# Routing scores of the mixture layer held in PSUM, their parts placed ahead of the output's low part

### Which function is being tuned?

```python
scores = jax.nn.sigmoid(xf @ gate_w.T)                 # 16 experts
original_scores = scores
scores = scores + expert_bias
sg = scores.reshape(T, G, E // G)                      # 4 groups of 4
group_scores = sg.max(axis=-1)
_, gidx = jax.lax.top_k(group_scores, TOPK_G)          # 2 groups
masked = jnp.where(gmask[:, :, None], sg, -jnp.inf).reshape(T, E)
_, idx = jax.lax.top_k(masked, TOPK)                   # 4 experts
w = jnp.take_along_axis(original_scores, idx, axis=1)
w = w / jnp.sum(w, axis=-1, keepdims=True)
...
y = jnp.einsum('teh,ehd,te->td', h, w2, cw)
```

### What does the change do?

The scores, the biased scores, the masked scores and the group maxima move from SBUF to the free half of the bank AO; the two comparisons read one side from a new SBUF copy; and each part of the routing stands ahead of the output's low part instead of behind the values' low part.

```diff
--- before.py
+++ after.py
@@ -1195,8 +1195,12 @@
 
         wg32, wg = sb("wg32", [P, DC, E], F32), sb("wg", [P, 2, DC, E], F16)
         bias = sb("bias", [P, E], F32)
-        score, biased_s, masked = (sb(n, [P, NO, E], F32) for n in ("score", "biased", "masked"))
-        gmax, grank, gsel = (sb(n, [P, NO, G], F32) for n in ("gmax", "grank", "gsel"))
+        SCORES = AO[:, OWN + NO * E:OWN + 2 * NO * E]
+        score, biased_s, masked = (
+            AO[:, OWN + k * NO * E:OWN + (k + 1) * NO * E].rearrange("p (t e) -> p t e", t=NO) for k in (1, 2, 3))
+        gmax = AO[:, OWN + 4 * NO * E:OWN + 4 * NO * E + NO * G].rearrange("p (t g) -> p t g", t=NO)
+        gmax_copy, masked_copy = sb("gmax_copy", [P, NO, G], F32), sb("masked_copy", [P, NO, E], F32)
+        grank, gsel = (sb(n, [P, NO, G], F32) for n in ("grank", "gsel"))
         gcmp, geq = sb("gcmp", [P, NO, G, G], F16), sb("geq", [P, NO, G, G], F16)
         ecmp, eeq = sb("ecmp", [P, NO, E, E], F16), sb("eeq", [P, NO, E, E], F16)
         lower_g, lower_e = sb("lower_g", [P, G, G], F16), sb("lower_e", [P, E, E], F16)
@@ -1447,7 +1451,7 @@
                     if n == LOGITS_STEP:
 
                         act.wait_ge(logits_done, 1)
-                        act.activation(score[:, :, :].rearrange("p t e -> p (t e)"), LOGITS, ACT.Tanh,
+                        act.activation(SCORES, LOGITS, ACT.Tanh,
                                        scale=0.5).then_inc(tanh_done, 1)
                     if n + 3 < NI:
                         high(n + 3, 0)
@@ -1540,6 +1544,8 @@
 
                 def output_lo(n):
                     dve.wait_ge(ao_hi, n + 1)
+                    if n > LOGITS_STEP:
+                        route(n - LOGITS_STEP - 1)
                     dve.scalar_tensor_tensor(out=at[:, n % 2, 1, :], in0=AO[:, 0:OWN], scalar=bv[:, n:n + 1],
                                              in1=at[:, n % 2, 0, :], op0=ALU.add, op1=ALU.subtract).then_inc(ao_lo, 1)
 
@@ -1547,8 +1553,9 @@
                 sel_e = gsel[:, :, :].rearrange("p t (g a) -> p t g a", a=1).broadcast_to([P, NO, G, EG])
 
 
-                def before(value, n, cmp_, eq):
-                    mine_ = value.rearrange("p t (e a) -> p t e a", a=1).broadcast_to([P, NO, n, n])
+                def before(value, copy, n, cmp_, eq):
+                    do(dve.tensor_copy(copy, value))
+                    mine_ = copy.rearrange("p t (e a) -> p t e a", a=1).broadcast_to([P, NO, n, n])
                     other = value.rearrange("p t (a e) -> p t a e", a=1).broadcast_to([P, NO, n, n])
                     do(dve.tensor_tensor(cmp_[:, :, :, :], other, mine_, ALU.is_gt))
                     do(dve.tensor_tensor(eq[:, :, :, :], other, mine_, ALU.is_equal))
@@ -1571,7 +1578,7 @@
                         do(dve.tensor_reduce(gmax[:, :, :], by_group(biased_s[:, :, :]), axis=AX.X, op=ALU.max))
                     if part == 1:
 
-                        before(gmax[:, :, :], G, gcmp, geq)
+                        before(gmax[:, :, :], gmax_copy[:, :, :], G, gcmp, geq)
                         ranks(G, lower_g, gcmp, geq, grank[:, :, :])
                         do(dve.tensor_scalar(gsel[:, :, :], grank[:, :, :], TOPK_G - 0.5, None, ALU.is_lt))
                     if part == 2:
@@ -1581,7 +1588,7 @@
                         do(dve.tensor_tensor(by_group(masked[:, :, :]), by_group(masked[:, :, :]), sel_e, ALU.add))
                     if part == 3:
                         dve.wait_ge(g_lo, 2)
-                        before(masked[:, :, :], E, ecmp, eeq)
+                        before(masked[:, :, :], masked_copy[:, :, :], E, ecmp, eeq)
                     if part == 4:
                         ranks(E, lower_e, ecmp, eeq, rank[:, :, :])
                     if part == 5:
@@ -1625,8 +1632,6 @@
                         output_lo(n)
                     if 0 <= n + 1 < NI:
                         low(n + 1, 2)
-                    if n > LOGITS_STEP:
-                        route(n - LOGITS_STEP - 1)
 
 
 def mixture(nc, A, xT, xo, x_own, zeros, experts, pieces, stored, psum):
```

### Where does the old version spend its time?

One profiled execution on the slowest core, in us unless ns is written; L12 is line 12 of the kernel. 1 busy time (PEld: TensorE's weight loads), 2 busy tenths in 40 slices (PEclk: granted clock), 3 DMA queues, 4 the chain that ended last, 5 costly groups with the idle time before them and its releaser, 6 DMA issues. The chain is left out here.

```text
span 384.6 us, 7355 instructions; the slowest of 8 cores (379.1 to 384.6 us)
## 1 busy us (share of the span) xinstructions
PE 319.7 (83%) x2767; PEld 211.8 (55%) x2767; DVE 310.6 (81%) x639; ACT 211.0 (55%) x368; POOL 192.3 (50%) x116
## 2 busy tenths in 40 slices
PE   6765479888798979999779997778778969999994
PEld 2331125444254445564358785556556858777883
DVE  5485966999989857878888799999999882988864
ACT  4372374596546757654477664445556852555321
POOL 6318457387448555712465563344544563667000
PEclk9895558999599999999999999998989999999999
DMA  7657650000002011300413211123122342352000
GB/s 191 191 126 247 159 235 2 2 3 0 2 0 106 6 58 56 113 0 2 144 44 100 79 56 57 55 61 91 77 87 86 97 156 85 95 162 95 2 2 27
DMA packets 15919, 30.36 MB, mean 79 GB/s; under 512 B 2137, under 2 KB 11227, under 8 KB 15884
## 3 DMA queue, kind: packets, MB, share of 16 engines
q1 hardware_dynamic: 15884, 29.89, 25.0%
HBM read 28.02 MB, written 1.84 MB: 78 GB/s over the span
## 5 line engine op out<-in xcount | busy, mean ns | idle before, releaser
L1249 POOL TENSOR_TENSOR a_pn<-a_ex,a_pn 128x768 f16<-128x768 f32 x16 | 26.3, 1642 | 60.5 <-DVE a_pn L1532 60.5
L86 PE MATMUL bank<-s_xT,b_wffn 128*128 128x512 f16 x192 | 51.5, 411 | 4.8 <-DVE b_g L990 4.8
L539 POOL TENSOR_TENSOR b_pT<-b_ex,b_pT 128x1280 f16<-128x1280 f32 x16 | 43.2, 2700 | 14.9 <-ACT b_pT L389 14.9
L1135 POOL TENSOR_TENSOR s_w<-s_stage_pieces,s_w 128x1600 f16<-128x1600 f32 (+2 forms) x13 | 39.6, 3049 | 15.2 <-ACT s_w L1126 14.6
L86 PE MATMUL bank<-s_wv,s_xT 128*128 128x128 f16 x384 | 26.3, 230 | 14.7 <-DVE a_qq L1505 14.7
L802 ACT ACTIVATE b_ex<-bank 128x512 f32<-128x512 f32 (+1 forms) x48 | 21.7, 527 | 29.7 <-PE bank L599 27.5
L377 POOL TENSOR_TENSOR b_hT<-b_gp,b_hT 128x512 f16<-128x512 f32 x15 | 21.2, 1412 | 30.7 <-ACT b_hT L808 30.7
L86 PE MATMUL bank<-s_xo,s_w 128*128 128x256 f16 x300 | 35.2, 273 | 0.0
L86 PEld LDWEIGHTS bank<-s_wv,s_xT 128*128 128x128 f16 x384 | 23.9, 103 | 16.2 <-DVE a_qq L1505 15.9
L86 PEld LDWEIGHTS bank<-s_xT,b_wffn 128*128 128x128 f16 x192 | 17.9, 103 | 25.9 <-DVE b_g L990 5.7
L1432 ACT ACTIVATE a_ex<-bank,a_nbias 128x512 f32<-128x512 f32 (+1 forms) x32 | 18.5, 579 | 24.8 <-DVE a_nbias L1520 23.5
(11 more groups left out here) (227 smaller groups left out, 782.8 us busy)
## 6 DMA issues: line engine op xcount, KB each, us to landing
s_stage_pieces<-in_w SPq DMA_DIRECT2D x8, 800.0 KB, 4.3
fp_codes<-in_codes SPq DMA_DIRECT2D x6, 512.0 KB, 8.1
fp_scales<-in_scales SPq DMA_DIRECT2D x6, 512.0 KB, 9.0
s_stage_pieces<-in_w SPq DMA_DIRECT2D x4, 768.0 KB, 5.1
b_stage<-in_wqk SPq DMA_DIRECT2D x4, 512.0 KB, 3.7
s_stage_pieces<-in_wo SPq DMA_DIRECT2D x4, 512.0 KB, 3.4
s_stage_pieces<-in_wqk SPq DMA_DIRECT2D x4, 512.0 KB, 4.1
qk_stacks<-b_raw SPq DMA_DIRECT2D x12, 128.0 KB
```

The costliest lines, as they stand in the source:

```text
L86: mm = pe.matmul(out, lhs[c][a], rhs[c][b], start=start and c == 0 and i == 0, stop=stop and c == n - 1 and i == 2, skip_group_check=True)
L539: pool.tensor_tensor(pT[:, h % 2, 1, :], ex[:, h % 2, :], pT[:, h % 2, 0, :], ALU.subtract).then_inc(p_lo, 1)
L1135: eng.tensor_tensor(lo, full, hi, ALU.subtract).then_inc(self.lo_done, 1)
L1249: pool.tensor_tensor(pn[:, n % 2, 1, :], ex[:, n % 2, :], pn[:, n % 2, 0, :], ALU.subtract).then_inc(pn_lo, 1)
```

### What were the times without the change?

| what | value |
|---|---|
| time, median of 2 runs | 385.11 us (384.31 to 385.91) |
| the profiled execution's own time | 386.37 us |
| its span (slowest core; all: 379.1 to 384.6) | 384.6 us |
| VectorE busy, whole span | 310.6 us (81%) |
| TensorE busy, whole span | 319.7 us (83%) |
| start of the output's low part, turns 2 to 10 | 219.81, 226.60, 235.53, 245.09, 254.21, 263.86, 273.72, 283.94, 293.79 |
| VectorE busy, 236 to 248 us | 11.57 of 12 us |
| TensorE busy, 236 to 248 us | 9.41 of 12 us |
| VectorE idle ahead of the keys' low part, turns 10 and 11 | 0.61, 0.79 us |

### What happened to the run time?

The edit saved 2.8% of the run time.

The changed kernel took 376.78 us in the median, the kernel before 387.29 us beside it: a ratio of 0.9724, 95% interval 0.9688 to 0.9759, a gain of about 10.7 us. The prediction was 376.0 us, a gain of 9.1 us on the 385.11 us known then. In some executions the cores of one die ran at a lower granted clock and took longer; the ratios, and the times of the four kernels under Experiments, leave these out.

What follows compares the result with a forecast made beforehand. The prediction took VectorE to bound the head loop's seven routing steps, TensorE the others. The seven parts' terms summed to a 9.4 us gain; on 385.11 us known then, it predicted 376.0 us, range 373.0 to 380.5.

Steps and rivals of the forecast that it cites:

- That VectorE sets the pace in the routing's turns and TensorE in the others: Second layer's head loop: steps with a routing part take 8.9 to 10.2 us, VectorE back to back; others 6.7 to 6.8.
- each part's first two SBUF operations wait out GpSimd's two: Every routing part before the change: waits follow GpSimd's operations; in step 3 the 128x32 bias addition takes 2.06 us.
- The gains per turn of parts 0, 2, 3 and 6: Head-loop turns 3, 5, 6 and 9: gains of 2.1, 1.0, 2.0 and 3.0 us, part 2 keeping one SBUF scaling.
- The forecast loss in the turn of part 1: Turn 4: two SBUF products remain, the part ends about 4.4 us after its start, low parts behind it; loss 0.8 us.
- The term of part 4: Turn 7: operands unchanged, between a gain of 0.4 us and a loss of 1.2; a loss of 0.4 taken.
- The term of part 5: Turn 8: the part loses its 3.15 us product and becomes mostly PSUM operations; gain 2.5 us.
- the later output's low part costs TensorE little: Head loop: the product waiting for output_lo comes after the query projection, which waits for vv anyway; no size given.
- The other side: Routing parts: a PSUM operand does not escape the wait, copies added and vv delayed; kernel 388 us, no separate chance given.

Runs made afterwards that it cites:

- the four kernels under Experiments: Kernel before with parts moved alone 385.5 us, with GpSimd cut finer 372.89; changed kernel with parts behind the values' low part 376.24, with filler matmuls 372.50.

### Why was the prediction right, and where its terms were not?

The gain of 10.7 us (ratio 0.9724, 0.9688 to 0.9759) has one main cause: operations of VectorE whose tensors all lay in SBUF (reductions and the smallest ones excepted) waited for GpSimd's operation under way, and with an input in PSUM they do not. The routing's bias addition, 128x32, went from 2.06 to 0.20 us under the same GpSimd operations; all the routing's operations from 25.9 to 12.5 us. Two measurements from opposite sides show it. From the first turn of the head loop that carries a part of the routing to the end of the loop it took 97.7 us before and 87.4 us after. With the scores kept in SBUF and only the parts moved ahead it took 97.0 us; with the PSUM tiles and the parts not moved ahead of the values' low part, 87.1 us. And with VectorE's program left as it was and GpSimd's operations cut into 4 and 5 pieces, the bias addition fell to 0.48 us, that stretch to 82.4 us and the kernel to 372.9 us (ratio 0.9553). The Trainium skill, page "SBUF — State Buffer", section "SBUF: two separate sides", has this as a pair of ports that VectorE and GpSimd share under an exclusive lock, held for a whole instruction, and taken by a VectorE instruction with two SBUF inputs or in a two-port mode. The traces agree: products of two SBUF tensors that waited end 0.02 us after GpSimd's operations do (233.58 after 233.56), GpSimd's take longer where VectorE came first (1.76 us for 1.65), and the bias addition, with one input in PSUM and one in SBUF, did not wait on any of the eight cores (0.20 us).

Point by point:

- That VectorE sets the pace in the routing's turns and TensorE in the others was right. A turn whose part fell to 0.6 us came down to 6.80 us, the length of a turn without a part (6.73 and 6.80 us in turns 10 and 11 before).
- That each part's first two SBUF operations wait out GpSimd's two did not hold in the last part. On the slowest core its cast slipped in between GpSimd's two operations (0.18 us), and the subtraction behind it waited (3.10 us); on six of the eight cores the cast waited (3.1 to 3.2 us) and the subtraction took 0.19. The sum is the same either way.
- The gains per turn of parts 0, 2, 3 and 6 (2.1, 1.0, 2.0 and 3.0 us forecast) measured 2.1, 1.2, 2.2 and 3.1 us. The forecast loss in the turn of part 1, whose two SBUF products still wait out both GpSimd operations, with the output's and the values' low parts now behind them, measured 0.6 us for 0.8. With the values' low part put ahead of the part and the output's left behind it there was no loss (9.51 us, 9.56 before).
- The term of part 4 was mis-sized: a loss of 0.4 us was taken and a gain of 1.1 us came. That part works on SBUF tiles alone, but in its new place its first product begins 0.16 us before GpSimd does and takes 0.42 us instead of 0.82; one wait of two is gone, and the reduction behind it runs while GpSimd works (0.69 us, as before). With the part 0.6 us later that product took 1.49 us and the turn 10.2 us instead of 8.8.
- The term of part 5 was too small, 2.5 us for 3.4. Its first operation, an SBUF scaling, slips in ahead in the same way (0.18 us for 0.85), and its reciprocal of two elements does not wait though GpSimd is at work (0.17 us), so the turn came down to TensorE's 6.80 us.
- So the routing's turns gained 12.6 us where the sum said 9.4. What brought the time back near the forecast was a step that the prediction did not have: 2.3 us were given back later. 1.6 us of it is TensorE's clock. Ahead of the last head's transposes TensorE waits 2.96 us for GpSimd, before and after; after the change the granted clock falls from 2.4 to 1.2 GHz about the end of that wait on seven of eight cores, before on one of eight, and the same 85 matmuls take 8.3 us or more instead of 6.7. With 12 filler matmuls in the wait the clock stayed at 2.4 GHz, and from the last softmax cast to the last output's low part it took 8.7 to 8.8 us on all cores instead of 10.4. The Trainium skill, page "TensorE: Matmul & The Clock Gate", section "HAM oscillation — how this bites in real kernels", describes a matmul loop whose waits for data each bring the lower clock on the matmuls behind them. Seven cores of the changed kernel agree; seven of the kernel before, with the same wait of 2.96 us, do not. The wait alone doesn't decide it: it was as long in the kernel with only the parts moved, where the clock fell on all eight cores, and in the one with the PSUM tiles and the parts behind the values' low part, where it fell on two. In the kernel before the clock had also fallen during the routing (0.87 to 0.95 in the turns from 249 to 289 us on core 5; 1.00 in those turns after the change). Why one kernel falls at that wait and another does not stays open.
- The other 0.7 us lie in turns 10 to 12 (21.6 to 22.3 us). No run isolates them.
- That the later output's low part costs TensorE little agrees with two turns, though no run tests it alone. In part 0's turn, where it now follows the part, the turn takes no longer than one without a part; and with the values' low part ahead and only the output's behind the 3.8 us of part 1, that turn was no longer than before (9.51 us, 9.56).
- The other side, that a PSUM operand does not escape the wait in these forms (388 us), is refuted: in the changed kernel no operation of the parts with a PSUM input took over 0.20 us, or 0.69 us for 512 elements, on any core.

The forecast time was good to 0.8 us, in part by luck: an underestimate of 3.2 us in the turns and a loss of 2.3 us behind them stood against each other, and the kernel before took 387.3 us beside the changed one instead of the 385.1 us that the forecast started from.

### What carries over to other kernels?

When a tiny VectorE operation takes microseconds, lay its end beside GpSimd's operations: if they end together, it waited, and the cost is set by the length of GpSimd's single operation, not by its own. Then either give it an input in PSUM, or cut GpSimd's operations; here the second, with no change to VectorE, was worth at least as much as the PSUM tiles with the earlier place (ratio 0.9553 against 0.9724). Putting it just ahead of GpSimd's start lets one operation through (0.42 us for 0.82) and makes the next one wait; alone it shortened the loop by 0.7 of 97.7 us. When one stage gets shorter, look at TensorE's granted clock behind the next long wait before adding the gain up.

### What did the hardware show beyond expectation?

- A waiting VectorE operation gets its turn at the next end of a GpSimd operation even when GpSimd has more to do: with `a_pn`, GpSimd's subtraction for the probabilities, cut into four, the bias addition was through after 0.48 us.
- Some SBUF operations did not wait, with GpSimd at work: reductions (0.19 us at 128x32, 0.69 at 128x512), the reciprocal of two elements (0.17 us) and the scaling of one element per partition (0.15 us in all 32 cases of a core, GpSimd at work or not). A cast of 128x32 fp32 to fp16 did wait, 1.63 us, and so did a scaling of 8 elements, 1.61 us.
- Cutting costs GpSimd little: `a_pn` in 4 took 2.07 us instead of 1.64, about 0.14 us for each further operation. It costs VectorE elsewhere: the softmax scaling of 512 elements, 0.49 us when it does not wait, took over 0.6 us in 56 of 128 cases on the eight cores instead of 8, and the loop's first two turns with a softmax took 5.86 and 5.87 us instead of 5.14 and 5.33.
